# A non-local block in fp32: tile 0's scores between the first theta strips, theta weights first, and two matmuls on ones ahead

## The chip, the cores and the metric

The kernel runs on one core of one Trainium2 chip. The time is device microseconds (us) of the execution, the median of 3 runs. Beside it there is one profiled execution, from which all rows come. Engines: PE is TensorE's matmuls, PEld its weight loads, DVE is VectorE, ACT ScalarE, POOL GpSimd, SP the queue that issues most DMAs; a name such as ACTq is the queue of that engine, where DMAs are issued.

## The reference

A non-local (attention-like) block over an image of 2 x 256 x 80 x 80, so N = 6400 positions per batch, with 128 inner channels. The softmax runs over axis 1, the positions n of theta.

```python
g_x     = proj(x, g_w, g_b)          # b, n, 128
theta_x = proj(x, theta_w, theta_b)  # b, n, 128
phi_x   = proj(x, phi_w, phi_b)      # b, 128, n
f = einsum('bnc,bcm->bnm', theta_x, phi_x)
f_div_C = softmax(f, axis=1)
y = einsum('bnm,bmc->bnc', f_div_C, g_x)
out = proj(y, W_w, W_b) + x
```

## The kernel before, in words

All scores of one key tile are kept on chip. A tile T is 128 positions m (50 tiles a batch, 100 in all). For a tile the kernel projects phi and g from a 128 x 256 piece of x (`project`, lines 401 to 411), multiplies phi with the whole theta (128 x 6400) into 128 x 6400 scores, takes the softmax along the row, and adds the product with g to `y_sum` (128 x 6400). Every fp32 operand of the large products is split into a rounded high part and a remainder (`theta_hi`, `theta_lo`, `phi_hi`, `phi_lo`, and so on), and each product is three matmul passes: hi by lo, lo by hi, hi by hi.

**Theta.** Once per batch theta is made in 8 strips of 800 columns. x comes in blocks of 400 columns (400 KB each) into 6 stage buffers; a strip is two blocks. For a strip PE does 4 matmuls with `w_theta` (L480, plain fp32, which the trace shows as 8 instructions), then ACT writes `theta_hi` (L559) and DVE writes `theta_lo` (L714) from the same PSUM buffer. Only after DVE's write is that buffer free.

**PSUM.** `pair` is two buffers of 1024 columns that are used in turn. Everything that isn't a product with g goes through them in one numbered sequence: theta strips, projections, score steps, output strips. Use n waits until use n - 2 is drained (`await_pair`, L388), and drains are counted by `pair_drained`. The products with g have their own two buffers, `y_pair`.

**Scores.** A tile's 6400 columns are 7 steps of 1024 columns (the last has 256). A step is 6 matmuls into one `pair` buffer (L397); DVE copies it to `scores` and takes the row maximum (L675). After 7 steps DVE reduces the maxima (L698), then ACT does the exponential over the whole row (L533).

**Order.** Period T, written out for each engine by hand, has the 7 score steps of tile T, the products of tile T - 2 between them, and, at step 4 (`PROJ_AT`), the projection of tile T + 1. Periods 0 and 1 have no products. Before period 0 all 8 theta strips of batch 0 stand in a row, with tile 0's projection between strips 3 and 4 in a `y_pair` buffer. phi's chain behind a projection is DVE `phi_full` (L614), ACT `phi_hi` (L511), POOL `phi_lo` (L577), and the first score step waits for it (`phi_ready`). In period 52 the output projection of batch 0 (L422 on PE, L635 on DVE) stands between the score steps.

**Loads.** SP issues x's blocks and the tiles of x; ACT's queue issues `w_theta` first, then the bias of theta, `w_phi`, `w_g`, their biases, `w_out` and its bias.

Of the kernel before, what the change touches and what calls it, by code (L numbers as in the profile page):

```python
# [5 lines left out]
def build_non_local_block(nc, x, g_wT, g_b, theta_wT, theta_b, phi_wT, phi_b, out_wT, out_b, out):  # L6
# [17 lines left out]
    B, C, H, W = x.shape  # L24
    N = H * W
    P = 128
# [13 lines left out]
    USES = STEPS + 1  # L40
# [10 lines left out]
    with ctx:  # L51
# [52 lines left out]
        tile0_projected = sem("tile0_projected")  # L104
        tile0_taken = sem("tile0_taken")
# [47 lines left out]
        FIRST_PROJ = 4  # L153
        WEIGHTS = 6
# [38 lines left out]
        def extra(T):  # L193
            return sum(STRIPS * (T >= b * TILES) + HB * STRIPS * (T > b * TILES + 2) for b in range(1, B))

        def period_base(T, e):

            return STRIPS + USES * T + e

        def theta_base(b):  # L200
            return period_base(b * TILES, extra(b * TILES - 1)) if b else 0

        def theta_use(b, j):
            return theta_base(b) + j

        def outputs_ahead(T, j):

            return 0 if output_in(T) is None else HB * strips_ahead(j)

        def projection(T, e):  # L210

            return period_base(T - 1, e) + PROJ_AT + outputs_ahead(T - 1, PROJ_AT - 1)

        def use(T, j, e):

            late = j >= PROJ_AT and runs(T)[3]
            return period_base(T, e) + j + late + outputs_ahead(T, j)

        def output_use(b, j, o):

            T = (b + 1) * TILES + 2
            if b < B - 1:
                ahead = next(i for i in range(STEPS) if strips_ahead(i) > j)
                return use(T, ahead, extra(T)) - HB * (strips_ahead(ahead) - j) + o

            return period_base(LAST + 1, extra(LAST)) - 1 + HB * j + o

        def buffer(par, idx):

            return (STRIPS + par * USES + idx) % 2  # L230

        def step_buffer(T, par, j):
            return buffer(par, j + (j >= PROJ_AT and runs(T)[3]))

        def schedule(period, theta):
            for b in range(B):
                theta(b)
                for T in range(b * TILES, (b + 1) * TILES):
                    period(T, T % 2, extra(T))
            for T in range(LAST + 1, LAST + 3):  # L240
                period(T, T % 2, extra(LAST))
# [37 lines left out]
        def _(sp):  # L279
# [72 lines left out]
            load_tile(0, 2, 0)  # L352
            load_tile(0, 3, 1)
            for t in range(4, TILES):
                load_tile(0, t, t % 2)
# [30 lines left out]
        def _(pe):  # L386
# [14 lines left out]
            def project(T, par, into, signal):  # L401


                pe.wait_ge(x_tile_in[par], (T - par) * 8 + 16)
# [6 lines left out]
                last.then_inc(signal, 1)  # L411

            def output_strip(b, j):


                pe.wait_ge(y_added, ((b + 1) * TILES - 1) * STEPS + step_of((j + 1) * STRIP - 1) + 1)
# [9 lines left out]
            def period(T, par, e):  # L426
                own, _, products, proj = runs(T)
                for j in range(STEPS):
                    if j == PROJ_AT and proj:
                        await_pair(projection(T + 1, e))  # L430
                        project(T + 1, 1 - par, pair[buffer(par, PROJ_AT)], pair_filled)
                    if output_in(T) is not None:
                        for i in range(strips_ahead(j - 1) if j else 0, strips_ahead(j)):
                            output_strip(output_in(T), i)
                    if own:
                        await_pair(use(T, j, e))
                        if j == 0:

                            pe.wait_ge(phi_ready, T + 1)
                        if isinstance(T, int) and T % TILES == 0:  # L440

                            pe.wait_ge(pair_drained, theta_use(T // TILES, (end(j) - 1) // STRIP) + 1)
                        parts = ((phi_lo[par], theta_hi), (phi_hi[par], theta_lo), (phi_hi[par], theta_hi))
                        product(pair[step_buffer(T, par, j)], parts, j).then_inc(pair_filled, 1)
                    if products:
                        if j == 0:

                            pe.wait_ge(g_ready, T - 1)
                        if is_last(T) and j < VECTOR_STEPS:

                            pe.wait_ge(tail_lo_ready, j + 1)
                        for k, first in lo_chunks(T - 2):
                            if j == first:

                                pe.wait_ge(lo_ready, lo_count(T - 2, k))
                        if since(T, 3) or j >= 2:

                            pe.wait_ge(y_added, (T - 2) * STEPS + j - 1)
# [290 lines left out]
```

## Time and profile before

| | |
|---|---|
| median of 3 runs | 1914.1 us (1913.99 to 1915.1) |
| the profiled execution | 1913.66 us, of it the span of the trace 1911.9 us |
| PE busy | 1896.1 us (99%) |
| DVE, POOL, ACT busy | 1654.8, 1537.1, 1291.8 us |
| start to the first score step of tile 1 | 43.08 us |
| period 1 | 43.08 to 55.06 us |

The times of rows are microseconds from the start of the span. A matmul's own duration includes its way through the array, so matmuls that follow each other overlap; the distance between two starts is what each costs.

### The profile page before, as it was taken

How to read it: one execution, taken by the hardware profiler on the slowest of the kernel's cores; microseconds unless marked ns; L12 is line 12 of the kernel's file. 1: busy time of each engine (PE TensorE's matmuls, PEld its weight loads, DVE VectorE, ACT ScalarE, POOL GpSimd, SP SyncE). 2: the span in 40 equal slices, each digit the busy share in tenths (PEclk: the TensorE clock that was granted, in tenths of full speed). 3: DMA queues.
4: the chain of work that ended last, by engine and by line, in shares of the span. 5: the costliest groups of instructions: out<-in, count | busy, mean ns of one | idle time of the engine just before them, and what ended most of it. 6: DMA issues, size and time to landing. Idle time of an engine off the chain costs nothing.

```text
span 1911.9 us, 23654 instructions
## 1 busy us (share of the span) xinstructions
PE 1896.1 (99%) x8856; PEld 1561.0 (82%) x8856; DVE 1654.8 (87%) x2550; ACT 1291.8 (68%) x918; POOL 1537.1 (80%) x603
## 2 busy tenths in 40 slices
PE   8999999999999999999999999999999999999998
PEld 5888888888888888888777888888888888888885
DVE  4888888888888888888688888888888888888887
ACT  2777777677677677677555767767767767767762
POOL 0888888888888888888466888888888888888883
PEclk9999999999999999999999999999999999999999
DMA  6000000000000000000443000000000000000106
GB/s 212 9 9 7 9 9 6 9 7 9 9 6 9 9 6 9 9 6 9 142 141 96 7 9 6 9 9 6 9 9 7 9 9 7 9 9 6 61 1 223
DMA packets 52784, 54.53 MB, mean 29 GB/s; under 512 B 3520, under 2 KB 50624, under 8 KB 52672
## 3 DMA queue, kind: packets, MB, share of 16 engines
q1 hardware_dynamic: 51136, 52.44, 8.6%
q8 instruction: 71, 1.16, 0.3%
q10 hardware_dynamic: 1536, 0.59, 0.1%
q14 instruction: 41, 0.34, 0.1%
HBM read 39.91 MB, written 13.11 MB: 28 GB/s over the span
## 4 chain that ended last, share of the span: by engine, by line
PE 97%; DMA 1%; DVE 1%; ACT 0%; SPq 0%; issue 0%; DVEq 0%
PE y_pair L397 44%; PE pair L397 44%; PE pair L480 2%; PE pair L409 2%; PE pair L406 2%; PE pair L422 2%; DMA out_dram<-stage 1%; ACT scores L533 0%; DVE scores L675 0%; DMA stage<-in_x_dram 0%; DMA w_theta<-in_theta_wT_dram 0%; DVE y_sum L687 0%; DVE stage L635 0%; DVE probs_lo L644 0%; DVE theta_lo L714 0%
## 5 line engine op out<-in xcount | busy, mean ns | idle before, releaser
L571 POOL TENSOR_TENSOR probs_lo<-scores,probs_hi 128x2048 fp32r<-128x2048 f32 (+2 forms) x399 | 1453.2, 3669 | 100.0 <-ACT probs_hi L508 100.0
L675 DVE TENSOR_SCALAR_CACHE_REDUCE scores<-pair 128x1024 f32<-128x1024 f32 (+1 forms) x700 | 776.4, 1109 | 125.1 <-PE pair L397 66.3
L508 ACT ACTIVATE probs_hi<-scores 128x2048 fp32r<-128x2048 f32 (+2 forms) x400 | 615.2, 1539 | 324.6 <-PE y_pair L397 321.5
L687 DVE TENSOR_TENSOR y_sum<-y_pair,y_sum 128x1024 f32<-128x1024 f32 (+1 forms) x686 | 761.2, 1110 | 79.8 <-PE y_pair L397 3.9
L533 ACT ACTIVATE scores<-scores,neg_max 128x6400 f32<-128x6400 f32 x100 | 565.9, 5659 | 4.1 <-DVE neg_max L698 4.1
L397 PE MATMUL pair<-theta_hi,phi_lo 128*128 128x512 f32 (+1 forms) x1300 | 409.5, 390 | 3.2 <-DVE scores L675 2.4
L397 PE MATMUL y_pair<-probs_hi,g_lo 128*128 128x512 f32 (+1 forms) x1300 | 400.9, 383 | 3.1 <-DVE y_sum L687 2.4
L397 PE MATMUL pair<-theta_lo,phi_hi 128*128 128x512 f32 (+1 forms) x1300 | 400.0, 383 | 0.0
L397 PE MATMUL y_pair<-probs_lo,g_hi 128*128 128x512 f32 (+1 forms) x1300 | 398.8, 382 | 0.0
L397 PE MATMUL y_pair<-probs_hi,g_hi 128*128 128x512 f32 (+1 forms) x1300 | 398.6, 382 | 0.0
L397 PE MATMUL pair<-theta_hi,phi_hi 128*128 128x512 f32 (+1 forms) x1300 | 398.3, 381 | 0.0
L397 PEld LDWEIGHTS y_pair<-probs_hi,g_lo 128*128 128x128 f32 x1300 | 244.0, 188 | 53.2 <-issue 3.2
L397 PEld LDWEIGHTS pair<-theta_lo,phi_hi 128*128 128x128 f32 x1300 | 244.0, 188 | 52.4
L397 PEld LDWEIGHTS pair<-theta_hi,phi_hi 128*128 128x128 f32 x1300 | 244.0, 188 | 49.2
L397 PEld LDWEIGHTS y_pair<-probs_lo,g_hi 128*128 128x128 f32 x1300 | 244.4, 188 | 48.0
L397 PEld LDWEIGHTS y_pair<-probs_hi,g_hi 128*128 128x128 f32 x1300 | 244.5, 188 | 47.9
L397 PEld LDWEIGHTS pair<-theta_hi,phi_lo 128*128 128x128 f32 x1300 | 230.1, 189 | 44.5 <-DVE scores L675 4.8
L577 POOL TENSOR_TENSOR phi_lo<-phi_full,phi_hi 128x128 fp32r<-128x128 f32 x100 | 45.8, 458 | 236.3 <-ACT phi_hi L511 236.3
L520 ACT ACTIVATE g_scaled<-g_full,inv_sum 128x128 f32<-128x128 f32 x100 | 40.5, 405 | 147.4 <-DVE inv_sum L650 147.4
L511 ACT ACTIVATE phi_hi<-phi_full 128x128 fp32r<-128x128 f32 x100 | 31.1, 311 | 73.2 <-DVE phi_full L614 73.2
L406 PEld LDWEIGHTS pair<-x_tile,w_phi 128*128 128x128 f32 x396 | 59.3, 190 | 8.7 <-DVE scores L675 0.4
L409 PE MATMUL pair<-w_g,x_tile 128*128 128x128 f32 x396 | 60.4, 275 | 0.0
(32 smaller groups left out, 596.3 us busy)
## 6 DMA issues: line engine op xcount, KB each, us to landing
stage<-in_x_dram SPq DMA_DIRECT2D x56, 400.0 KB, 4.2
x_tile<-in_x_dram SPq DMA_DIRECT2D x100, 128.0 KB, 2.2
out_dram<-stage SPq DMA_DIRECT2D x24, 400.0 KB, 3.9
scores<-in_x_dram SPq DMA_DIRECT2D x4, 800.0 KB, 5.3
out_dram<-scores SPq DMA_DIRECT2D x4, 800.0 KB, 4.0
w_theta<-in_theta_wT_dram ACTq DMA_DIRECT2D x1, 128.0 KB, 4.3
w_phi<-in_phi_wT_dram ACTq DMA_DIRECT2D x1, 128.0 KB, 5.7
w_g<-in_g_wT_dram ACTq DMA_DIRECT2D x1, 128.0 KB, 6.2
```

Source lines behind the costliest of these rows:

```text
L397: last = nc.tensor.matmul(into[:, at - start(j):at - start(j) + width], stationary[:, :], moving[:, at:at + width], start=i == 0, stop=i = ...
L406: nc.tensor.matmul(into[:, 0:P], w_phi[:, k, :], x_tile[par][:, k, :], start=k == 0, stop=k == KC - 1)
L409: last = nc.tensor.matmul(into[:, BANK:BANK + CI], x_tile[par][:, k, :], w_g[:, k, :], start=k == 0, stop=k == KC - 1)
L422: last = nc.tensor.matmul(halves[n % 2][:, h, :], w_out[:, o * P:(o + 1) * P], y_sum[:, at:at + HALF], start=True, stop=True)
L480: last = nc.tensor.matmul(halves[n % 2][:, h, :], w_theta[:, k, :], stage[:, u % STAGES, k, :], start=k == 0, stop=k == KC - 1)
L508: nc.scalar.activation(chunk(probs_hi, k), chunk(scores[q], k), ACT.Copy).then_inc(hi_ready, 1)
L520: nc.scalar.activation(g_scaled[:, :], g_full[q][:, :], ACT.Copy, scale=inv_sum[q][:, :])
L533: nc.scalar.activation(scores[q][:, :], scores[q][:, :], ACT.Exp, bias=neg_max[q][:, :], accum_out=row_sum[q][:, :]).then_inc(exp_done, 1)
L571: nc.gpsimd.tensor_tensor(probs_lo[:, columns], scores[q][:, columns], probs_hi[:, columns].bitcast(f32), ALU.subtract).then_inc(lo_ready, 1)
L577: nc.gpsimd.tensor_tensor(phi_lo[par][:, :], phi_full[:, :], phi_hi[par][:, :].bitcast(f32), ALU.subtract).then_inc(phi_ready, 1)
L675: nc.vector.tensor_scalar(columns_of(scores[par], j), pair[step_buffer(T, par, j)][:, 0:end(j) - start(j)], 0.0, None, ALU.add, ALU.max, a ...
L687: made = nc.vector.tensor_tensor(columns_of(y_sum, j), products_of, columns_of(y_sum, j), ALU.add)
```

## The change

1. **Order of the start.** One function `walk` gives PE and DVE one order, and numbers the uses of `pair` from it. Tile 0's projection comes after strip 1, into `pair`. Score steps 0 to 4 of tile 0 stand between strips, each as soon as the strips it reads are projected. Tile 1's projection comes after step 4, then steps 5 and 6. Period 0 as a stretch of its own is gone. From period 1 on the order on PE is as before.
2. **ACT** takes `theta_hi` of strips 0 to 2, then tile 0's `phi_hi`, then strips 3 to 7, then tile 1's `phi_hi`.
3. **Loads.** `w_theta` is SP's first DMA. ACT's queue issues the bias of theta, waits until `w_theta` has landed, then issues `w_phi`, `w_g` and their biases. `w_out` and its bias go to the SP queue behind batch 0's blocks. The tile of x for tile 0 stands behind three blocks instead of two, that for tile 1 behind six.
4. **Ones.** DVE sets 512 columns of `scores[1]` to 1.0 first, and PE multiplies them twice (128 x 512, fp32, into a `y_pair` buffer that nothing reads) ahead of the first theta strip.
5. **Period 52.** The reciprocal of a tile's row sum, in DVE's program, stands behind the output strips of step 3 instead of ahead of them.

```diff
-        FIRST_PROJ = 4
-        WEIGHTS = 6
+        FIRST_PROJ = 1
+        SECOND_PROJ = STEPS - 2
+        WEIGHTS = 4
...
+        def strips_before_step(j):
+
+            return sum(i * STRIP < end(j) for i in range(STRIPS))
+
+        def walk(theta, project, score, products, output, close):
+            step = 0
+            for j in range(STRIPS):
+                theta(0, j)
+                if j == FIRST_PROJ:
+                    project(0)
+                while step < SECOND_PROJ and strips_before_step(step) <= j:
+                    score(0, step)
+                    step += 1
+            project(1)
+            for j in range(step, STEPS):
+                score(0, j)
+            close(0)
+            for T in range(1, LAST + 3):
...
+            sp.dma_start(w_theta[:, :, :], theta_wT.rearrange("(k p) c -> p k c", p=P)).then_inc(theta_weights_in, 16)
             load_theta(0, 0)
             load_theta(0, 1)
+            load_theta(0, 2)
             load_tile(0, 0, 0)
+            load_theta(0, 3)
+            load_theta(0, 4)
+            load_theta(0, 5)
             load_tile(0, 1, 1)
-            for i in range(2, BLOCKS):
+            for i in range(STAGES, BLOCKS):
                 load_theta(0, i)
+            sp.dma_start(w_out[:, :], out_wT).then_inc(output_weights_in, 16)
+            sp.dma_start(bias_out[:, :], out_b).then_inc(output_weights_in, 16)
...
+            pe.wait_ge(warm_ready, 1)
+            for _ in range(WARM):
+                nc.tensor.matmul(y_pair[1][:, 0:BANK], scores[1][:, 0:P], scores[1][:, 0:BANK], start=True, stop=True)
+            pe.wait_ge(theta_weights_in, 16)
+            walk(theta, project, score, products, output_strip, close)
...
-            load_weight(w_theta, theta_wT).then_inc(theta_weights_in, 16)
             act.dma_start(bias_theta[:, :], theta_b.rearrange("(p a) -> p a", a=1)).then_inc(theta_bias_in, 16)
+            act.wait_ge(theta_weights_in, 16)
             load_weight(w_phi, phi_wT).then_inc(weights_in, 16)
...
+            for j in range(STRIPS):
+                theta(0, j)
+                if j == FIRST_PROJ + 1:
+                    round_phi(0)
+            round_phi(1)
...
+            nc.vector.memset(scores[1][:, 0:BANK], 1.0).then_inc(warm_ready, 1)
+            dve.wait_ge(theta_bias_in, 16)
+            walk(theta, project, score, products, output_strip, close)
```

PE's program from its start, before. L480 is a strip (4 matmuls each), L406 and L409 the projection, L397 a score step in three pairs:

```order
L480 MATMUL pair<-stage,w_theta 128x400 x16
L406 MATMUL y_pair<-x_tile,w_phi 128x128 x2
L409 MATMUL y_pair<-w_g,x_tile 128x128 x2
L480 MATMUL pair<-stage,w_theta 128x400 x16
L397 MATMUL pair<-theta_hi,phi_lo 128x512 x2
L397 MATMUL pair<-theta_lo,phi_hi 128x512 x2
L397 MATMUL pair<-theta_hi,phi_hi 128x512 x2
```

The same of the change, from the two matmuls on ones to strip 4 (L497 ones, L487 strips, L427 and L430 the projection, L414 score steps):

```order
L497 MATMUL y_pair<-scores 128x512 x2
L487 MATMUL pair<-stage,w_theta 128x400 x8
L427 MATMUL pair<-x_tile,w_phi 128x128 x2
L430 MATMUL pair<-w_g,x_tile 128x128 x2
L487 MATMUL pair<-stage,w_theta 128x400 x4
L414 MATMUL pair<-theta_hi,phi_lo 128x512 x2
L414 MATMUL pair<-theta_lo,phi_hi 128x512 x2
L414 MATMUL pair<-theta_hi,phi_hi 128x512 x2
L487 MATMUL pair<-stage,w_theta 128x400 x4
L414 MATMUL pair<-theta_hi,phi_lo 128x512 x2
L414 MATMUL pair<-theta_lo,phi_hi 128x512 x2
L414 MATMUL pair<-theta_hi,phi_hi 128x512 x2
```

After strips 0 and 1 and the projection, PE has strip 2, step 0, strip 3, step 1. It goes on with strip 4, step 2, strips 5 and 6, step 3, strip 7, step 4, tile 1's projection, steps 5 and 6.

DVE's program from its start, before (L714 is `theta_lo`, L675 drains a score step, L698 the maximum over the row):

```order
L714 SCALAR_TENSOR_TENSOR theta_lo<-pair,bias_theta,theta_hi 128x800 x4
L610 TENSOR_TENSOR g_full<-y_pair,bias_g 128x128
L614 TENSOR_SCALAR phi_full<-y_pair,bias_phi 128x128
L714 SCALAR_TENSOR_TENSOR theta_lo<-pair,bias_theta,theta_hi 128x800 x4
L675 TENSOR_SCALAR scores,step_max<-pair 128x1024 x4
L610 TENSOR_TENSOR g_full<-pair,bias_g 128x128
L614 TENSOR_SCALAR phi_full<-pair,bias_phi 128x128
L675 TENSOR_SCALAR scores,step_max<-pair 128x1024 x2
L675 TENSOR_SCALAR scores,step_max<-pair 128x256
L698 TENSOR_REDUCE neg_max<-step_max 128x1
```

And of the change, the end of that stretch, from strips 5 and 6 on (L713 is `theta_lo`, L680 a score step):

```order
L713 SCALAR_TENSOR_TENSOR theta_lo<-pair,bias_theta,theta_hi 128x800 x2
L680 TENSOR_SCALAR scores,step_max<-pair 128x1024
L713 SCALAR_TENSOR_TENSOR theta_lo<-pair,bias_theta,theta_hi 128x800
L680 TENSOR_SCALAR scores,step_max<-pair 128x1024
L628 TENSOR_TENSOR g_full<-pair,bias_g 128x128
L632 TENSOR_SCALAR phi_full<-pair,bias_phi 128x128
L680 TENSOR_SCALAR scores,step_max<-pair 128x1024
L680 TENSOR_SCALAR scores,step_max<-pair 128x256
L706 TENSOR_REDUCE neg_max<-step_max 128x1
```

Step 4's drain now stands between `theta_lo` of strip 7 and tile 1's projection.

## Rows read from the trace of the kernel before

**Rows 1.** The page: PE's busy time; the clock in 40 slices.

```profile
PE 1896.1 (99%) x8856; PEld 1561.0 (82%) x8856; DVE 1654.8 (87%) x2550; ACT 1291.8 (68%) x918; POOL 1537.1 (80%) x603
PEclk9999999999999999999999999999999999999999
```

**Rows 2.** The chain that ended last, first 80 us: start, length, what.

```profile
0.74 4.25 DMA w_theta<-in_theta_wT_dram
...
5.03 13.99 PE pair L480 x32
...
19.46 0.45 PE y_pair L409 x4
19.91 10.76 PE pair L480 x32
...
58.08 1.36 PE pair L397 x6
...
72.62 0.35 PE pair L397 x3
```

**Rows 3.** Timeline of PEld, 5 to 12 us: start, length, instruction.

```profile
5.86 0.34 PEld L480 LDWEIGHTS pair<-stage,w_theta 128*128 128x128 f32 x1 [0.33 <-issue]
...
10.53 0.34 PEld L480 LDWEIGHTS pair<-stage,w_theta 128*128 128x128 f32 x1 [0.33 <-issue]
11.13 0.53 PEld L480 LDWEIGHTS pair<-stage,w_theta 128*128 128x128 f32 x2 [0.27 <-issue]
```

**Rows 4.** Timeline of ACT, 2 to 24 us.

```profile
5.25 1.28 ACT L550 ACT_TABLE_LOAD   x1 [5.25 <-issue]
...
13.69 0.93 ACT L559 ACTIVATE theta_hi<-pair,bias_theta 128x800 fp32r<-128x800 f32 x1 [1.98 <-PE pair L480]
...
22.64 0.93 ACT L559 ACTIVATE theta_hi<-pair,bias_theta 128x800 fp32r<-128x800 f32 x1 [2.65 <-PE pair L480]
23.46 0.30 ACT L511 ACTIVATE phi_hi<-phi_full 128x128 fp32r<-128x128 f32 x1
```

**Rows 5.** Timeline of all engines, 23 to 44 us, in order of time.

```profile
23.84 0.46 POOL L577 TENSOR_TENSOR phi_lo<-phi_full,phi_hi 128x128 fp32r<-128x128 f32 x1 [23.40 <-ACT phi_hi L511]
...
30.70 0.93 ACT L559 ACTIVATE theta_hi<-pair,bias_theta 128x800 fp32r<-128x800 f32 x1 [1.76 <-PE pair L480]
...
31.66 1.05 DVE L714 SCALAR_TENSOR_TENSOR theta_lo<-pair,bias_theta,theta_hi 128x800 fp32r<-128x800 f32 x1 [1.64 <-ACT theta_hi L559]
...
32.76 0.30 PEld L397 LDWEIGHTS pair<-theta_hi,phi_lo 128*128 128x128 f32 x2 [1.15 <-DVE theta_lo L714]
...
34.26 0.61 PE L397 MATMUL pair<-theta_hi,phi_lo 128*128 128x512 f32 x2
34.46 1.22 DVE L675 TENSOR_SCALAR_CACHE_REDUCE scores<-pair 128x1024 f32<-128x1024 f32 x1 [0.61 <-PE pair L397]
...
35.75 0.73 PE L397 MATMUL pair<-theta_hi,phi_lo 128*128 128x512 f32 x2
...
43.08 0.73 PE L397 MATMUL pair<-theta_hi,phi_lo 128*128 128x512 f32 x2 [0.74 <-DVE scores L675]
```

**Rows 6.** DMAs: issues in 2.8 to 3.9 us, by size and time to landing.

```profile
stage<-in_x_dram SPq DMA_DIRECT2D x1, 400.0 KB, 8.5
bias_g<-in_g_b_dram ACTq DMA_DIRECT2D x1, 64.0 KB, 6.9
```

**Rows 7.** Stretches: length, busy time of each engine, clock, DMA share, GB/s.

```profile
0.00:4.00 4.00, 0.00 (x0) 0.00 (x0) 0.00 (x0) 0.00 (x0) 0.20 (x4) 1.00 0.48 129
4.00:10.00 6.00, 4.97 (x8) 2.66 (x9) 0.00 (x0) 1.49 (x2) 0.00 (x0) 1.00 0.97 299
10.00:10.50 0.50, 0.50 (x2) 0.20 (x1) 0.00 (x0) 0.00 (x0) 0.00 (x0) 1.00 0.97 326
```

**Rows 8.** Period 52, timelines of ACT and DVE (998 to 1008 us).

```profile
998.25 0.40 ACT L520 ACTIVATE g_scaled<-g_full,inv_sum 128x128 f32<-128x128 f32 x1 [11.43 <-DVE inv_sum L650]
...
1006.77 0.28 DVE L610 TENSOR_TENSOR g_full<-pair,bias_g 128x128 f32<-128x128 f32 x1
```

More of the change, by code:

```diff
@@ new lines, in build_non_local_block, with number, projection @@
+        pair_use = {}
+        def number(*key):
+            pair_use[key] = len(pair_use)
+        walk(theta=lambda b, j: number("theta", b, j),
+             project=lambda T: number("project", T),
+             score=lambda T, j: number("score", T, j),
+             products=lambda U, j: None,
+             output=lambda b, j: [number("output", b, j, o) for o in range(HB)],
+             close=lambda T: None)
+        def theta_use(b, j):
+            return pair_use["theta", b, j]
+        def projection(T):
+            return pair_use["project", T]
@@ L243, in y_buffer, with use @@
+        def use(T, j):
+            return pair_use["score", T, j]
+        def output_use(b, j, o):
+            return pair_use["output", b, j, o]
         def y_buffer(par, j):
@@ L424, in output_strip @@
                     last.then_inc(pair_filled, 1)
[L426 to L458, printed above, removed]
-                        parts = ((g_lo[par], probs_hi), (g_hi[par], probs_lo), (g_hi[par], probs_hi))
-                        product(y_pair[y_buffer(par, j)], parts, j).then_inc(y_filled, 1)
-                    if is_last(T):
-                        for i in range(strips_after(j - 1) if j else 0, strips_after(j)):
-                            output_strip(B - 1, i)
@@ L485, in _, with score @@
-            schedule(period, theta)
+            def score(T, j):
+                par, n = T % 2, use(T, j)
+                await_pair(n)
+                if j == 0:
+                    pe.wait_ge(phi_ready, T + 1)
+                if T % TILES == 0:
+                    pe.wait_ge(pair_drained, theta_use(T // TILES, (end(j) - 1) // STRIP) + 1)
+                parts = ((phi_lo[par], theta_hi), (phi_hi[par], theta_lo), (phi_hi[par], theta_hi))
+                product(pair[n % 2], parts, j).then_inc(pair_filled, 1)
@@ new lines, in invert_sum, with score @@
+            def invert_sum(U):
+                dve.wait_ge(exp_done, U + 1)
+                nc.vector.reciprocal(inv_sum[U % 2][:, :], row_sum[U % 2][:, :]).then_inc(inv_ready, 1)
+            def score(T, j):
+                par, n = T % 2, use(T, j)
+                if j == RECIP_AT and T >= 1:
+                    invert_sum(T - 1)
+                dve.wait_ge(pair_filled, n + 1)
+                if T >= 2 and chunk_of(j) is not None:
+                    dve.wait_ge(lo_ready, (T - 2) * CHUNKS + chunk_of(j) + 1)
+                nc.vector.tensor_scalar(columns_of(scores[par], j), pair[n % 2][:, 0:end(j) - start(j)],
+                                        0.0, None, ALU.add, ALU.max,
+                                        accum_out=step_max[par][:, j:j + 1]).then_inc(pair_drained, 1)
```

262 lines of the change are left out of this document (116 added, 146 removed).

## The prediction

> **What bounds the kernel now.** I read the page first: PE is busy 99% of the span, at the full clock in every slice by the record [rows 1]. So from period 2 on nothing but PE's own work counts, and there the change leaves PE's order as it is. What it can move is the start, and there I read the chain, then the timelines of the single engines. The chain goes from the landing of `w_theta` at 4.99 us into PE, which then works through 8 strips and a projection without a break until about 30.5 us; a strip costs 10.76 / 4 = 2.69 us there [rows 2]. Then the chain leaves PE: ACT's `theta_hi`, DVE's `theta_lo`, and only at 32.76 does step 1 of tile 0 start [rows 5]. Period 1 begins at 43.08 [rows 5]. The change is judged by where this point goes, since all that follows hangs on it in the same way: step 5, step 6, maximum, exponential.
>
> Two things in the start are to be seen. First, PE begins cold although the granted clock reads 1.00: between 5.86 and 10.53 there are 7 distances of weight loads of 0.667 us each, while from 11.13 on 32 instructions take 10.76 us, 0.336 each [rows 3, 2]. That is the 1.2 GHz level against 2.4 for 11.13 - 5.03 = 6.1 us, and it costs half of it, 3.05 us. PE stood idle before. Second, x arrives hardly faster than PE takes it: 299 GB/s in 4 to 10 us [rows 7], and block 3, issued at 3.38, lands 8.5 us later, at 11.9 [rows 6], when PE is just about to want it (10.36 + one cold instruction + three warm ones = 12.0).
>
> **Prices.** A strip 2.68 us, a full score step 1.36, the short one 0.35, a projection 2 x 0.45 = 0.89 [rows 2]. How long a `pair` buffer is held: the drain starts 0.20 after PE goes on to the next work (34.26 to 34.46), 0.25 for a strip; ACT starts on strip 7 at 30.70 and PE may go on at 32.76 [rows 5]. So a strip's buffer is free 2.06 + 0.25 = 2.31 us after PE leaves it, a step's (34.26 to 35.75) 1.49 us. PE after a wait is slow for one pair of matmuls: 0.73 against 0.61 [rows 5], 0.13 us each time. With phi: `phi_hi` ends and POOL's `phi_lo` is done at 24.30, 1.66 after `theta_hi` started at 22.64 [rows 4, 5].
>
> **The order of the start, step by step.** All from E1, where PE leaves strip 1. Before, E1 is 13.69 - 0.25 = 13.44 [rows 4], so period 1 starts 29.64 us behind it. Work in this is 6 strips 16.08, two projections 1.78, scores 6 x 1.36 + 0.35 = 8.51, together 26.37; waits are 3.27.
>
> The work is the same in the change. Its waits:
> - Strip 2 is use 3 of `pair` and needs strip 1's buffer. Between them is only the projection, so 2.31 - 0.89 = 1.42.
> - Step 0 needs `phi_lo` of tile 0. ACT has `theta_hi` of strip 2 ahead of `phi_hi`, so nothing of phi is done until strip 2 is through: 0.25 + 1.66 + 0.05 = 1.96 of wait behind strip 2. Behind it on PE stand strip 3 and all the rest. Before, this chain lay under the strips 4 to 7.
> - Strip 3 and step 1 find their buffers free (3.4 after strip 2; 2.7 after step 0).
> - Strips 4, 5 and 7 and tile 1's projection each need the strip that is one step back. Only a step of 1.36 lies between: 2.31 - 1.36 = 0.95, four times, 3.80. Strip 6 follows strip 5 and needs step 2's buffer: free.
> - Step 5 needs step 4's. DVE takes step 4 only behind strip 7's `theta_lo`, and is done 2.27 + 1.29 = 3.56 after strip 7; PE is there at 2.31 + 0.13 + 0.89 = 3.33: 0.2.
> - Step 0 of tile 1 needs step 5's: 1.49 - 0.35 = 1.14, as before (it is in the 3.27).
> - Seven of these waits end with a slow pair of 0.13: 0.9.
>
> The sum is 1.42 + 1.96 + 3.80 + 0.2 + 1.14 + 0.9 = 9.4, against 3.27: **6.1 us more**, so period 1 starts 35.8 behind E1. Its bounds: without any slow pair 5.2; with a slow pair at double the price 7.0.
>
> **What the early part gives.** DVE's memset has no row; between POOL's tiny one of 0.1 and half of a 1024-column step, 0.6, PE may start on the ones at 0.9 to 1.4 us. Two matmuls of 512 columns are 4 instructions of 0.667 x 512 / 400 = 0.85 cold, 3.4 us: done by 4.3 to 4.8. `w_theta` is then in (4.99 before with half the data of block 0 beside it; now it is alone in front), block 0 is issued 0.45 later than before and lands between 4.7 and 5.2. I put the first strip at 4.8. If the cold stretch lasts 6.1 us of work as before, it ends at 7.4, four instructions of strip 0 are cold, the other four warm: strip 0 ends at 4.8 + 2.67 + 1.33 = 8.8, strip 1's first half at 10.1. Its second half needs block 3. Ahead of it and with it were 2.49 MB before (w_theta, four blocks, two tiles of x, w_phi, w_g, bias_g, w_out); now `w_out` and tile 1's piece are behind it, 2.23 MB. The old record reaches 0.52 MB by 4 us and 2.31 MB by 10 us, 2.47 at 10.5 [rows 7]: block 3 landed 1.4 us behind its last byte, so now at 9.7 + 1.4 = 11.1. PE waits one microsecond for it, and E1 = 11.1 + 1.34 = 12.4, **1.0 us earlier** than before. The clock's gain is thus mostly taken by the loads. Bounds: warm from the first strip and no wait for loads 4.8 + 5.36 = 10.2, so 3.3 gained; cold until 11.13 as before 13.8, so 0.4 lost.
>
> **What costs nothing, and its cover.** w_phi, w_g and the biases are issued at 4.0 to 6.1 and by 6.9 for `bias_g` [rows 6] land by 12.5; tile 0's projection could wait 1.4 us beyond E1 unharmed, since strip 2 waits anyway. ACT has its table load (1.28, [rows 4]) after four issues, done at about 7.7, and is first wanted at 8.8. Period 52: the reciprocal moves behind two output strips, which are 16 fp32 instructions of 0.336, 5.4 us. ACT's g_scaled goes from 998.25 to about 1003.7 and g_hi ends near 1004.4; DVE's g_full, which needs it, comes at 1006.77 [rows 8]. That cover is 2.4 us; were it gone, DVE would be late by what is missing, and PE behind it. I take zero.
>
> **Sum.** 6.1 - 1.0 = +5.1 us. The profiled execution took 1913.66 us, of it 1911.9 the span, and 1.8 around it that stays; it becomes 1918.8. The median is 0.4 above that execution: **1919.2 us**, 0.27% slower. About 0.2% (3.8 us) is what a measurement of this kernel can tell from no change.
>
> **The rivals.**
> - *Interleaving hides the waits: faster.* The strips are bound by PE and the loads, the old period 0 waits for DVE (from 32.76 to 43.08 PE has 8 us of work). Mixed, DVE's drains of steps could lie under strips, all 3.27 us of waits go, and with the 1.0 of the start it is 4.3 us faster: 1909.8. For it: DVE's step drains do get covered in this order. Against it: the mix puts a strip's drain, 2.31 through two engines, under one step of 1.36. It decides at a drain of 1.36 or less; the rows have 2.31. The Trainium skill has this as a rule: "Perfetto Trace Analysis", section "Optimization Strategy", says that where the most contended engine changes from regime to regime, performance may be improved by interleaving the regimes; by it the time would be the 1909.8 just worked out.
> - *Early gain larger, waits at their lower bound: no change to be told.* Loads run ahead without `w_out` and E1 is 11.4 or less: 2.0 gained or more, 5.2 to 6.1 lost: +2 to +3.8, 1916.1 to 1917.9. For it: 326 GB/s in the half microsecond from 10 us on. Against: 299 over the six before [rows 7].
> - *The clock falls again.* Waits of 1.4 and 2.0 us follow closely; the longest idle time of the weight loads in the old start was 1.15 [rows 5]. Another stretch like the first would cost 3.05: 1922.2.
>
> **Chances.** Forecast 0.66, clock falls 0.07, small loss 0.2, faster 0.07. The slower cases are 0.73, same 0.20, faster 0.07. Range: down to 1916.0 (the lower bounds of both terms) and up to 1921.5 (7.0 lost, nothing gained); outside lie most of the faster case and the falling clock.
>
> **What would show it.** Period 1 begins at about 48.2 instead of 43.08. PE idle ahead of strip 2 by 1.4 for `theta_lo`, of step 0 by about 2.0 for POOL's `phi_lo`, of strips 4, 5, 7 and the second projection by 0.95 for `theta_lo`. ACT's `theta_hi` of strip 1 starts near 12.65. From period 1 to the end the length is as before. It is wrong if a strip's buffer is free sooner than 2.3 us, if `phi_hi` isn't held behind strip 2, or if strip 0 starts and warms up so early, with loads that follow, that E1 is near 10.

## The result: 0.28% slower

| | before | with the change |
|---|---|---|
| median of the runs | 1914.41 us (8 runs) | 1920.35 us (8 runs) |
| lowest to highest | 1913.49 to 1918.34 | 1918.71 to 1921.29 |
| profiled execution, span | 1913.66, 1911.9 | 1921.29, 1919.5 |
| granted clock, mean | 1.00 | 0.998 |

The ratio is 1.0028, with an interval of 1.0019 to 1.0038. 1919.2 was forecast, with a range of 1916.0 to 1921.5.

The two profiles differ by 1919.5 - 1911.9 = 7.6 us of span. First the page of the changed kernel, against [rows 1]: PE is busy 5.4 us longer. By stretches, 2.4 of them lie in the start, where the added instructions on ones take 3.8 and the strips take less than before, 1.6 in period 52 and 1.4 behind it. This profiled execution is the slowest of the eight, 0.94 us above their median, while that of the kernel before was 0.75 below its own; the medians differ by 5.94 us, not by 7.6.

```profile
PE 1901.5 (99%) x8860; PEld 1563.0 (81%) x8860; DVE 1654.8 (86%) x2551; ACT 1291.7 (67%) x918; POOL 1537.8 (80%) x603
PEclk9999999999999999999999999999999999999999
```

The timeline of PE in the first 47 us, changed kernel (start, length, instruction, and in brackets the idle time ahead of it with what ended it):

```profile
1.45 3.78 PE L497 MATMUL y_pair<-scores 128*128 128x512 f32 x4 [1.45 <-DVE scores L717]
5.18 6.18 PE L487 MATMUL pair<-stage,w_theta 128*128 128x400 f32 x16
12.34 0.71 PE L427 MATMUL pair<-x_tile,w_phi 128*128 128x128 f32 x4 [0.98 <-DMA bias_g<-in_g_b_dram]
...
13.46 2.95 PE L487 MATMUL pair<-stage,w_theta 128*128 128x400 f32 x8
18.22 0.70 PE L414 MATMUL pair<-theta_hi,phi_lo 128*128 128x512 f32 x2 [1.80 <-issue]
...
24.64 2.95 PE L487 MATMUL pair<-stage,w_theta 128*128 128x400 f32 x8 [0.74 <-DVE theta_lo L713]
...
29.69 5.64 PE L487 MATMUL pair<-stage,w_theta 128*128 128x400 f32 x16 [0.71 <-DVE theta_lo L713]
...
37.44 2.95 PE L487 MATMUL pair<-stage,w_theta 128*128 128x400 f32 x8 [0.72 <-DVE theta_lo L713]
...
42.50 0.71 PE L427 MATMUL pair<-x_tile,w_phi 128*128 128x128 f32 x4 [0.72 <-DVE theta_lo L713]
...
46.62 0.73 PE L414 MATMUL pair<-theta_hi,phi_lo 128*128 128x512 f32 x2 [0.98 <-DVE scores L680]
```

Period 1 begins at 46.62 instead of 43.08 [rows 5]: 3.54 us later. Ahead of strips 4, 5 and 7 and of tile 1's projection, each of which comes right behind a step, PE now waits for `theta_lo`. Strip 3 also comes behind a step and starts without a wait (19.68), since step 0 itself was late by 1.80 us; strip 6 comes behind strip 5 and has none either. Ahead of tile 0's projection PE waits 0.98 us for `bias_g`. From one strip to the next with a step between them PE takes 29.69 - 24.64 = 5.05 us there, of which 2.68 + 1.36 = 4.04 is work. The brackets show 0.71 of the missing 1.01, since the modelled end of the last matmul runs some 0.3 past the point where PE could have gone on.

The timeline of ACT in the same stretch gives E1, with the 0.25 of the prediction, as 11.40 - 0.25 = 11.15, and the order of `theta_hi` of strip 2 and `phi_hi`:

```profile
8.45 0.93 ACT L562 ACTIVATE theta_hi<-pair,bias_theta 128x800 fp32r<-128x800 f32 x1 [1.46 <-PE pair L487]
11.40 0.93 ACT L562 ACTIVATE theta_hi<-pair,bias_theta 128x800 fp32r<-128x800 f32 x1 [2.02 <-PE pair L487]
16.46 0.93 ACT L562 ACTIVATE theta_hi<-pair,bias_theta 128x800 fp32r<-128x800 f32 x1 [4.13 <-PE pair L487]
17.28 0.30 ACT L525 ACTIVATE phi_hi<-phi_full 128x128 fp32r<-128x128 f32 x1
```

So the path behind E1 is 46.62 - 11.15 = 35.47 us long; before it was 43.08 - 13.44 = 29.64. **5.83 us are lost by the order and 2.29 gained ahead of it.** The gain comes from both sources. Strip 0 takes 8.20 - 5.18 = 3.02 us, so about one of its eight instructions is at the 1.2 GHz level and not all eight (0.336 more for each). And the loads run faster, as the stretches of the changed kernel say (length, busy time by engine, clock, DMA share, GB/s), against 299 in [rows 7]:

```profile
4.00:10.00 6.00, 6.00 (x15) 2.65 (x14) 0.50 (x1) 2.41 (x3) 0.00 (x0) 1.00 1.07 352
```

From period 1 to period 52, the one in which the second half of the rows is stored and loaded, nothing differs: from 46.62 to the maximum at 981.83 are 935.21 us, before from 43.08 to 978.29 also 935.21. Period 52 itself, maximum to maximum, took 1019.57 - 978.29 = 41.28 us before and takes 1026.44 - 981.83 = 44.61 now: **3.33 us more**, which I had put at zero. The chain of work there, before:

```profile
981.38 3.23 DMA out_dram<-stage
...
985.04 5.87 DMA out_dram<-stage
...
991.36 5.18 DMA out_dram<-stage
...
1002.55 1.66 PE pair L397 x6
1004.20 1.39 PE y_pair L397 x6
1005.59 0.45 PE pair L406 x4
```

and with the change:

```profile
984.92 3.23 DMA out_dram<-stage
...
988.59 7.29 DMA out_dram<-stage
...
996.32 5.45 DMA out_dram<-stage
...
1007.84 1.70 PE pair L414 x6
1009.54 2.56 PE y_pair L414 x6
1012.10 0.81 PE pair L427 x4
```

The chain runs through stores whose buffers the next loads want. A store that took 5.87 us now takes 7.29. What follows on it is late, DVE waits for the load, and PE for DVE (timelines of DVE and of PE, changed kernel):

```profile
1006.74 2.01 DVE L653 SCALAR_TENSOR_TENSOR stage<-pair,bias_out,stage 128x800 f32<-128x800 f32 x2 [2.51 <-DMA stage<-in_x_dram]
```

```profile
1007.84 0.73 PE L414 MATMUL pair<-theta_hi,phi_lo 128*128 128x512 f32 x2 [1.79 <-DVE stage L653]
```

Shifted by the 3.54 of the start, PE would have been at this place at 1002.55 + 3.54 = 1006.09: it is 1.75 late. The other 1.58 is the clock: `y_pair` costs 2.56 for 1.39, the projection 0.81 for 0.45. (These are the 1.6 us of busy time in this period.) The granted clock says the same, in the stretches (columns as above):

```profile
1005.00:1010.00 5.00, 3.21 (x12) 2.07 (x11) 2.50 (x4) 1.15 (x3) 0.38 (x1) 0.93 0.96 275
1010.00:1015.00 5.00, 5.00 (x19) 3.81 (x19) 2.74 (x6) 1.65 (x2) 0.72 (x3) 0.73 0.95 284
1015.00:1020.00 5.00, 5.00 (x20) 3.36 (x19) 4.15 (x5) 0.92 (x1) 4.36 (x1) 1.00 0.98 321
```

The rest of the span is 893.06 us after 892.33, 0.73 more; its clock is 0.83 in one stretch of the end, where it was 1.00 before:

```profile
1880.00:1890.00 10.00, 8.26 (x26) 5.43 (x25) 8.28 (x9) 4.18 (x3) 8.70 (x3) 0.83 0.29 111
```

The 0.73 don't come from the change. PE has a wait of 1.74 us in this place in the kernel before too, first before, then with the change:

```profile
1875.73 0.70 PE L397 MATMUL y_pair<-probs_hi,g_lo 128*128 128x512 f32 x2 [1.74 <-DVE y_sum L687]
1882.58 0.71 PE L414 MATMUL y_pair<-probs_hi,g_lo 128*128 128x512 f32 x2 [1.74 <-DVE y_sum L696]
```

All 13 profiles of this document have this wait, 1.73 or 1.74 us. The clock fell behind it in 4 of them (the change, ones in halves, four buffers, and the first of the last three kernels below), and their rest is 893.0 to 893.1 us; in the other 9 it stayed at 1.00, and the rest is 892.3.

3.54 + 3.33 + 0.73 is the 7.6 of the two profiles. Of these only the first term was forecast, and 1.58 + 0.73 = 2.31 are the granted clock of one execution. Over the eight executions of the change the mean granted clock goes from 0.998 to 1.0, with spans of 1919.5 to 1916.9.

### The profile page after: what moved, and what is told of

It is laid out like the page before. It is cut to its first block, busy times and chain, and to the rows that moved or that the text cites. A ratio compares the mean times of both kernels' runs of the same rounds, so it can differ in the third digit from the quotient of the medians.

```text
span 1919.5 us, 23663 instructions
## 1 busy us (share of the span) xinstructions
PE 1901.5 (99%) x8860; PEld 1563.0 (81%) x8860; DVE 1654.8 (86%) x2551; ACT 1291.7 (67%) x918; POOL 1537.8 (80%) x603
## 4 chain that ended last, share of the span: by engine, by line
PE 97%; DMA 2%; DVE 1%; ACT 0%; issue 0%; ACTq 0%; SPq 0%; DVEq 0%
PE y_pair L414 44%; PE pair L414 44%; PE pair L427 2%; PE pair L430 2%; PE pair L487 2%; PE pair L445 2%; DMA out_dram<-stage 1%; DMA bias_g<-in_g_b_dram 0%; ACT scores L547 0%; DMA stage<-in_x_dram 0%; DVE theta_lo L713 0%; DVE scores L680 0%; ACT theta_hi L562 0%; DVE y_sum L696 0%; DVE stage L653 0%
## 5 line engine op out<-in xcount | busy, mean ns | idle before, releaser
L680 DVE TENSOR_SCALAR_CACHE_REDUCE scores<-pair 128x1024 f32<-128x1024 f32 (+1 forms) x700 | 776.1, 1109 | 125.4 <-PE pair L414 66.7
L414 PE MATMUL pair<-theta_hi,phi_lo 128*128 128x512 f32 (+1 forms) x1300 | 410.2, 390 | 5.8 <-DVE scores L680 2.2
L414 PE MATMUL y_pair<-probs_hi,g_lo 128*128 128x512 f32 (+1 forms) x1300 | 401.8, 384 | 2.4 <-DVE y_sum L696 2.4
L414 PE MATMUL pair<-theta_lo,phi_hi 128*128 128x512 f32 (+1 forms) x1300 | 400.0, 383 | 0.0
L414 PE MATMUL y_pair<-probs_lo,g_hi 128*128 128x512 f32 (+1 forms) x1300 | 399.9, 383 | 0.0
L414 PE MATMUL y_pair<-probs_hi,g_hi 128*128 128x512 f32 (+1 forms) x1300 | 399.5, 382 | 0.0
L414 PE MATMUL pair<-theta_hi,phi_hi 128*128 128x512 f32 (+1 forms) x1300 | 398.4, 381 | 0.0
L414 PEld LDWEIGHTS y_pair<-probs_hi,g_lo 128*128 128x128 f32 x1300 | 244.3, 188 | 52.7 <-issue 3.2
L414 PEld LDWEIGHTS pair<-theta_lo,phi_hi 128*128 128x128 f32 x1300 | 244.0, 188 | 52.4
L414 PEld LDWEIGHTS y_pair<-probs_lo,g_hi 128*128 128x128 f32 x1300 | 245.1, 189 | 48.3
L414 PEld LDWEIGHTS y_pair<-probs_hi,g_hi 128*128 128x128 f32 x1300 | 245.2, 189 | 48.2
L414 PEld LDWEIGHTS pair<-theta_hi,phi_hi 128*128 128x128 f32 x1300 | 244.0, 188 | 49.2
L414 PEld LDWEIGHTS pair<-theta_hi,phi_lo 128*128 128x128 f32 x1300 | 230.1, 189 | 47.3 <-DVE stage L653 5.1
L427 PEld LDWEIGHTS pair<-x_tile,w_phi 128*128 128x128 f32 x400 | 60.3, 192 | 11.4 <-DMA bias_g<-in_g_b_dram 1.6
L427 PE MATMUL pair<-x_tile,w_phi 128*128 128x128 f32 x400 | 61.4, 276 | 1.7 <-DMA bias_g<-in_g_b_dram 1.0
```

What stands on the lines that cost most here:

```text
L414: last = nc.tensor.matmul(into[:, at - start(j):at - start(j) + width], stationary[:, :], moving[:, at:at + width], start=i == 0, stop=i = ...
L427: nc.tensor.matmul(into[:, 0:P], w_phi[:, k, :], x_tile[par][:, k, :], start=k == 0, stop=k == KC - 1)
L680: nc.vector.tensor_scalar(columns_of(scores[par], j), pair[n % 2][:, 0:end(j) - start(j)], 0.0, None, ALU.add, ALU.max, accum_out=step_max ...
```

## The experiments

In the expectations theory A is the prediction's (the order makes PE wait for buffers and for `phi_lo`), B its counterpart (the order is free, the time goes elsewhere), and P came up with the second set: the ones displace PE's loading of its own code, which then meets a store in period 52. All times of period 1 are those of the profiled execution. The ratios are against the kernel before, run again along with each set of experiments; its median was 1914.63, 1914.20 and 1915.38 us in the three sets, so medians of different sets, or of a set and the first result, don't tell a difference of 1 us.

**The two halves of the change, each alone.** The order alone: the changed kernel with the old places of the loads and no ones.

```
-            sp.dma_start(w_theta[:, :, :], ...).then_inc(theta_weights_in, 16)
...
-            nc.vector.memset(scores[1][:, 0:BANK], 1.0).then_inc(warm_ready, 1)
...
+            load_weight(w_theta, theta_wT).then_inc(theta_weights_in, 16)
...
+            act.dma_start(w_out[:, :], out_wT).then_inc(weights_in, 16)
```

> The new order of the start alone: w_theta first on ACT's queue, the x blocks and the other weights as before, no ones. Theory A (the order makes PE wait for buffers and for phi_lo): PE leaves strip 1 at 13.4 us as before, period 1 begins 35.5 us later, at 48.9, and the time is 5.8 us above the kernel before, near 1920.2. Theory B (the order costs nothing and the loads or the ones cost the time): period 1 at about 43, 1914.4. Theory C (interleaving hides waits, and something else costs): below 1914.

Measured: 1919.76 us, ratio 1.0032 (1.0019 to 1.0044); period 1 at 48.77, E1 at 13.29, so 35.48 between them. That is the changed kernel's number to 0.01 and 5.84 over the old one, and its span of 1917.4 is 5.5 over the old: the order's price is shown by itself. PE's timeline has the waits in their predicted places:

```profile
15.61 2.95 PE L476 MATMUL pair<-stage,w_theta 128*128 128x400 f32 x8 [1.21 <-DVE theta_lo L701]
20.36 0.70 PE L405 MATMUL pair<-theta_hi,phi_lo 128*128 128x512 f32 x2 [1.79 <-issue]
26.78 2.95 PE L476 MATMUL pair<-stage,w_theta 128*128 128x400 f32 x8 [0.72 <-DVE theta_lo L701]
```

Period 52 is 41.11 here, with the reciprocal moved just as in the change: that move costs nothing.

The early part alone: the kernel before with the new loads, the memset and the ones.

> The old order of the start with the new loads and the ones. Theory A: PE leaves strip 1 at about 11.2 us, then 29.6 us as before, period 1 at 40.8, 2.3 us under the kernel before, near 1912.1. Theory B: as slow as the change, near 1920. If later blocks of x become the bound, period 1 begins between 41 and 43 and the time is 1912 to 1914.

Measured: 1914.19, ratio 0.9998 (0.9990 to 1.0007). E1 comes at 10.81, 2.6 us earlier, but strip 2 then finds its block not landed (0.56 of wait) and period 1 starts at 41.68, 1.4 earlier. Period 52 took 43.00, 1.7 longer, and ate it. The 1912.1 expected was missed by 2.1 us; the other case of the expectation, later blocks of x as the bound, has the start right (41 to 43) and the time but for 0.2. By the median the early part bought nothing.

**Ones and loads apart.** The changed kernel without ones:

```
-            for _ in range(WARM):
-                nc.tensor.matmul(y_pair[1][:, 0:BANK], scores[1][:, 0:P], scores[1][:, 0:BANK], start=True, stop=True)
```

> The change without the memset and the two matmuls on ones. Theory A: the first strip starts at 5.0 (block 0), is cold for 6.1 us, PE leaves strip 1 at 13.4 instead of 11.15, period 1 begins 2.3 us later than in the change, at 48.9, time 2.3 above the change, near 1922.6. If the ones give nothing (loads bound the first two strips, as the prediction had it in part): within 1 us of the change.

Measured: 1918.96, ratio 1.0029 (1.0018 to 1.0040). E1 at 12.14 and period 1 at 47.62: the ones give 1.0 us of the 2.3, the loads 1.3. Yet this kernel is no slower than the changed one (1.4 less by the median, and 1.0029 for 1.0028 by the ratio), where 1922.6, 2.3 more, were expected. Its period 52 took 41.88, not 44.61. This turned the question to that period.

The kernel before with the ones alone, the loads as they were:

> The kernel before with the memset and the two matmuls on ones, loads and order as before. Start: the strips begin at 5.0 as before and warm up sooner, but block 3 lands at 11.9 as before; PE leaves strip 1 at 13.2, not earlier than 0.3 us before the old 13.44, period 1 at 42.8 to 43.1. Theory P: the code load lies 8 us into period 52, the third store takes 5.2 us instead of 3.2, PE waits there for 1.8 us, and the time is 1 to 3.5 us above the kernel before, 1915.5 to 1918. If the late store has to do with the new loads and not with the ones: 1914.4 or less.

Measured: 1915.94, ratio 1.0010 (1.0001 to 1.0019). Strip 0 is through early, then PE stands twice for x, and period 1 starts at 43.07, where it did before:

```profile
9.63 1.61 PE L486 MATMUL pair<-stage,w_theta 128*128 128x400 f32 x4 [1.35 <-DMA stage<-in_x_dram]
12.03 6.98 PE L486 MATMUL pair<-stage,w_theta 128*128 128x400 f32 x20 [0.79 <-DMA stage<-in_x_dram]
```

The ones are worth nothing without the loads, and the period 52 of this kernel, too, is 1.5 us longer.

**What the order's waits are made of.** `phi_hi` ahead of `theta_hi` of strip 2 on ACT:

```
-                if j == FIRST_PROJ + 1:
+                if j == FIRST_PROJ:
```

> The change with one line moved on ACT: phi_hi of tile 0 ahead of theta_hi of strip 2. Theory A: step 0 no longer waits 2.0 us for phi_lo, period 1 begins at 44.5 instead of 46.6, time 2.1 under the change, near 1918.2. If that wait is only exchanged for another: the time of the change.

Measured: 1918.35, ratio 1.0022 (1.0013 to 1.0031). The wait of 1.80 ahead of step 0 is gone, but the stretch behind E1 is only 1.05 shorter, 34.42: strip 3 now waits 0.72 for its buffer, which step 0's delay had covered. A wait taken away uncovered the next, and I had expected twice as much. That the median comes near the 1918.2 expected is luck: it is 2.0 below the change's, which the 1.05 of this path doesn't account for.

Then tile 0's projection and score steps in `y_pair`'s two buffers, which stand idle until period 1, so that strips keep `pair` to themselves:

```
+                kind = "y_pair" if key in (("project", 0), *(("score", 0, j) for j in range(STEPS))) else "pair"
...
-                if since(n, 2):
-                    pe.wait_ge(pair_drained, n - 1)
+                if placed[n][1] is not None:
+                    pe.wait_ge(pair_drained, placed[n][1] + 1)
```

> The change with phi_hi of tile 0 ahead of theta_hi of strip 2, and tile 0's projection and score steps written to the two y_pair buffers, which nothing else needs before period 2; strips stay in pair. Theory A (a strip's drain of 2.3 us under one step of 1.36 is what the order costs): the waits for theta_lo go, PE works on from the landing of bias_g at 12.3 us, 26.4 us of work and 0.3 of the rest, period 1 at about 39, 4 us under the kernel before: 1910.5, plus up to 2.5 if period 52 has its late store. Theory B (mixing strips and steps is slow for another reason): period 1 at 43 or later, 1914 or more.

Measured: 1914.27, ratio 1.0000 (0.9991 to 1.0009). Period 1 starts at 40.35, 29.65 behind E1 (10.70) where it was 34.42, and no strip waits for `theta_lo`: ACT's `theta_hi` of strips 2 to 5 come 4.06 to 4.07 apart, a strip and a step (4.04) with almost nothing between. The first three:

```profile
16.76 0.93 ACT L582 ACTIVATE theta_hi<-pair,bias_theta 128x800 fp32r<-128x800 f32 x1 [1.73 <-PE pair L507]
20.83 0.93 ACT L582 ACTIVATE theta_hi<-pair,bias_theta 128x800 fp32r<-128x800 f32 x1 [3.14 <-PE pair L507]
24.89 0.93 ACT L582 ACTIVATE theta_hi<-pair,bias_theta 128x800 fp32r<-128x800 f32 x1 [3.13 <-PE pair L507]
```

So the cost was the two buffers, not the interleaving. Expected were period 1 at about 39 and 1910.5 us, or up to 1913.0 with a late store: the start came 1.3 later, since PE goes on from `bias_g` at 12.87 instead of 12.3 and waits 0.50 us for `phi_lo` ahead of period 1, and the median is 1.3 above the upper figure. Of the 2.73 us that period 1 is ahead of the old kernel, 2.25 are left at period 52 (its maximum comes at 976.04 against 978.29): from period 1 on exponential, reciprocal and DVE's drains are a chain of their own. Period 52 took 43.32 and took most of the rest, 2.04.

**Period 52.** The view of the DMAs has a queue for code, q8, with 71 packets of 16 KB in the run. In the changed kernel one of them falls 9 us behind the maximum of period 52, into the store that is late (DMAs of 990 to 991 us: queue, packets, MB, share of 16 engines):

```profile
q1 hardware_dynamic: 254, 0.38, 102.8%
q8 instruction: 1, 0.02, 5.9%
```

Before, it fell one microsecond ahead of that maximum. In the table it stands against the rest for each profile, by the start of the stretch of 1 us that holds it. "Store" is the time from the issue of the fourth store of the period to the next load, which waits until the third store has freed its buffer. Then come the waits of DVE for a load and of PE for DVE, and the mean granted clock of the period.

| kernel | code load, from the maximum | store | DVE's wait | PE's wait | clock | period 52 |
|---|---|---|---|---|---|---|
| before | -1 | 3.2 | 0.8 | 0 | 1.00 | 41.28 |
| order alone | -1 | 3.3 | 0.6 | 0 | 1.00 | 41.11 |
| change without ones | -1 | 3.4 | 1.4 | 0.69 | 1.00 | 41.88 |
| change, ones in halves | -6 | 3.4 | 1.2 | 0.50 | 1.00 | 41.78 |
| the change | +9 | 5.2 | 2.5 | 1.79 | 0.96 | 44.61 |
| early part alone | +9 | 5.2 | 2.5 | 1.78 | 1.00 | 43.00 |
| ones alone | +9 | 5.2 | 2.3 | 1.54 | 1.00 | 42.82 |
| `phi_hi` first | +9 | 5.2 | 3.0 | 2.29 | 0.96 | 45.09 |
| four buffers | +8 | 5.1 | 2.8 | 2.06 | 1.00 | 43.32 |

The length of the period is that of the kernel before, plus PE's wait, plus some 1.5 us where the clock fell. The two are not the same thing: with the early part alone PE waits as long as with the change, and the clock stays where it was (wait of PE, and the stretches in which the change had 0.93 and less):

```profile
1002.92 0.73 PE L407 MATMUL pair<-theta_hi,phi_lo 128*128 128x512 f32 x2 [1.78 <-DVE stage L649]
```

```profile
1000.00:1005.00 5.00, 3.22 (x13) 2.09 (x12) 2.40 (x3) 0.00 (x0) 0.00 (x0) 1.00 1.00 278
1005.00:1010.00 5.00, 5.00 (x24) 3.33 (x23) 4.02 (x7) 0.31 (x1) 1.92 (x2) 1.00 1.02 297
```

So of the 3.33 us of the change 1.75 go with the late store, and 1.58 with a clock that another execution with the same wait kept. A second queue of code, q14, has its one packet of the period 31 us or more behind the maximum in every kernel, too late for these stores.

The fourth row is a test of it: the same columns of ones in twice as many instructions, which PE works through in the same 3.78 us.

```
-            for _ in range(WARM):
-                nc.tensor.matmul(y_pair[1][:, 0:BANK], scores[1][:, 0:P], scores[1][:, 0:BANK], start=True, stop=True)
+            for _ in range(2 * WARM):
+                nc.tensor.matmul(y_pair[1][:, 0:BANK // 2], scores[1][:, 0:P], scores[1][:, 0:BANK // 2],
+                                 start=True, stop=True)
```

> The change with four matmuls on ones of 256 columns instead of two of 512: the same time on PE, two more matmuls in its code. The start as in the change (period 1 at 46.6, or up to 0.8 later with a longer cold stretch). Theory P: what counts is where the code load falls; if it is still 8 us into period 52 the store takes 5.2 us again and the time is about 1920; if it moved away, 3.2 and about 1918.

Measured: the code load is at -6, the third store on time (the fourth issued at 988.81, the next load at 992.24), and period 52 lasts 41.78, 2.8 less than the change's. Of these 1.3 are PE's wait, 0.50 for 1.79, and the rest is the clock, which did not fall here. The span is 1916.8 for 1919.5. The median is 1919.51, ratio 1.0028 (1.0018 to 1.0037), the ratio of the change itself: the gain is one of the profiles, and the medians don't show it.

**A version that beats both.** Four buffers, the first projection behind strip 2, no ones:

```
-        FIRST_PROJ = 1
+        FIRST_PROJ = 2
...
-                while step < SECOND_PROJ and strips_before_step(step) <= j:
+                while step < SECOND_PROJ and strips_before_step(step) <= j and j > FIRST_PROJ:
```

> As e5_four_buffers, without the ones, with tile 0's projection behind strip 2 instead of strip 1 and steps 0 and 1 behind strip 3. PE leaves strip 1 at 12.1 and doesn't wait for bias_g; period 1 at 12.1 + 26.4 + 0.5 = 39.0. Theory P (two matmuls on ones shift PE's code loading in period 52 into the way of a store): none here, so the third store of period 52 is followed by its load after 3.2 to 3.4 us, period 52 is 41.1 to 41.9 us long, and the time is near 1910.3. Against theory P, if the late store is chance: 5.2 us as likely as not.

Measured: 1912.66, ratio 0.9991 (0.9982 to 0.9999), period 1 at 40.16, 1.2 later than expected, and 2.4 us above the 1910.3. Period 52 took 45.36, with a PE wait of 2.52 and a clock of 0.96: there are no ones in this kernel, yet the code load stands at +3 and now delays the *first* load (7.0 behind the maximum, 5.3 before). The late store thus goes with the place of the load and not with the ones, and "none here" in the expectation was wrong.

With tile 1's projection moved behind strip 7, ahead of step 4 of tile 0:

```
+                if j == STRIPS - 1:
+                    project(1)
```

> As e6_best, with tile 1's projection directly behind strip 7, ahead of step 4, so that phi_lo of tile 1 is ready before period 1. Period 1 at 39.5 instead of 40.2, period 2 some 2.7 to 3 us earlier than in the kernel before. Theory P (the code load's place in period 52): with the load outside the first three stores (1 us ahead of the period, or earlier) period 52 is 41.1 to 41.9 us long and the time 1911.4; with it 3 to 9 us into the period 42.8 to 45.4 and 1912.5 to 1914.

Measured: 1912.34, ratio 0.9984 (0.9975 to 0.9993), code load at +3, period 52 of 46.91 at a clock of 0.93. This profile is the slowest of the kernel's twelve executions, 5.2 us above their median. The same with ones as in the change:

> As f1_best with the two matmuls of 512 columns on ones. The start 0.5 to 1 us earlier than f1_best. Where its code load falls can't be said ahead; theory P: outside the stores 1910.8, in their way 1912 to 1914, and the third store's 3.2 or 5.2 us goes with it.

Measured: 1913.60, ratio 0.9989 (0.9981 to 0.9998), code load at +4, period 52 of 45.62 at a clock of 0.96, also the slowest of its eleven. And with ones in halves:

> As f2_best_ones with four matmuls of 256 columns instead of two of 512: the same time on PE, so the same start; only the code is two matmuls longer. Theory P: a difference to f2_best_ones of more than 1 us goes with another place of the code load in period 52; without theory P the two are the same time.

Measured: **1910.73, ratio 0.9976 (0.9967 to 0.9985)**. The code load is at -5, period 52 is 41.43 long at a clock of 1.00, and PE waits 0.2 in it. Period 1 starts at 38.94 for 38.38 with the whole ones, yet the median is 2.9 us lower, in the same set: here the medians show the difference too. In the chain its stores take 5.64 and 5.62 us, near what they took before the change, and PE is at this place 8.3 us earlier than in the changed kernel:

```profile
981.88 5.64 DMA out_dram<-stage
...
987.96 5.62 DMA out_dram<-stage
...
999.54 1.65 PE pair L435 x6
1001.19 1.39 PE y_pair L435 x6
1002.58 0.44 PE pair L448 x4
```

## Why the prediction came out as it did

**The order's price: right.** 6.1 us were worked out, 5.83 measured, and 5.84 with the order alone. By its parts: strip 2 starts 13.46 - 11.15 = 2.31 behind E1, as said, but by another wait: PE stands 0.98 ahead of the projection, for `bias_g`, and not 1.4 ahead of strip 2 for `theta_lo`. The two ended together here, as the cover of 1.4 us for the projection was just enough; with the order alone the 1.21 ahead of strip 2 are there. Step 0's wait is 1.80 for the 1.96 said; POOL's `phi_lo` is not named in the row, which says "issue", but with `phi_hi` moved the wait goes, so it was this. Each of the four waits of 0.95 with its slow pair of 0.13 was to be 1.08, and is 1.01. The last wait, for step 5's buffer, is 46.62 - 45.48 = 1.14, as said.

**The early part: mis-sized.** The term "1.0 us earlier" is 2.3. What failed in it is the landing of block 3 at 11.1: it was issued at 3.28 and landed 6.4 later, at 9.7, so that E1 is 9.7 + 1.34 + 0.1 and not 12.4. I had carried the old 299 GB/s over, though the loads behind it were lighter, and it was 352. The cold part was also shorter, strip 0 ending at 8.2 and not 8.8. The case "early gain larger" had the size right (2.0 or more gained, E1 at 11.4 or less), but put the time at 1916.1 to 1917.9. Without what follows its time would have been met at its upper end: 1914.4 + 3.5 = 1917.9.

**"From period 1 to the end as before": failed.** It holds to the hundredth up to period 52, and fails there by 3.33 us and at the end by 0.73. The step that failed is that period 52 was put at zero for the reciprocal's sake alone; 1.75 us of wait for a late load came instead, and 2.3 us of clock in both places. I had looked at period 52 only for the reciprocal, which indeed costs nothing. I had not asked how near PE was there to waiting for the loads. The kernel before was at that edge: DVE waited 0.8 us for a load there and PE not at all. A store that is 2 us late goes through to PE almost in full, 1.75. The order of the period is unchanged, so nothing in it could be read as touched; the late store comes where the code load falls among the stores.

**The clock.** The rival "the clock falls again" expected this in the start, from waits of 1.4 and 2.0 us. There the clock did not fall. It fell in period 52, behind 1.79 us of PE idle, for 1.6 us of cost, half the 3.05 of that rival, and again near the end, behind 1.74 us, for 0.7. Neither fall is settled by the length of the wait: behind 1.80 us in the start of the same execution, and behind 1.78 and 2.06 us in period 52 of other kernels, the clock stayed.

**The sum.** The profiled execution was to take 1918.8 us and took 1921.29, 2.5 more: the start came out 1.6 better than forecast (3.54 for 5.1), and period 52 with the end 4.1 worse. That 1919.2 is only 1.15 below the measured median is luck in part: two misses of opposite sign, and a profiled execution that was taken to lie 0.4 below the median and lies 0.9 above it.

**The rival that interleaving hides the waits: refuted for two buffers, true for four.** Here two kernels divide it: 35.48 us behind E1 with two buffers, against 40.35 - 10.70 = 29.65 with four and 1.96 us of wait for `bias_g` among them. The point from which it was to decide, a drain no longer than the work between, is what the four buffers bring about in another way. The Trainium skill ("Perfetto Trace Analysis", section "Optimization Strategy") says that interleaving regimes with different busiest engines may improve performance; these runs agree where a strip's buffer has two steps and a strip of time to be drained (2.31 in 5.40), and speak against it where it has the step alone (2.31 in 1.36).

**What stays open.** Why a few instructions more or less on PE shift its code load by up to 15 us (-6 with four more than in the change, which is at +9, and -1 with four fewer) was not found. That the load and the late store go together is shown: in all 5 profiles with it at -6 to -1 period 52 lasts 41.1 to 41.9 us, in all 8 with it at +3 to +9 it lasts 42.8 to 46.9, and in the two pairs that differ only in the form of the ones it changes with that form, 44.61 to 41.78 and 45.62 to 41.43 (the clock has some 1.5 us of each). That the packet is the cause of the delay, and how 16 KB cost a store 2 us, was not measured by itself. Each kernel has one profile, so whether the packet falls in the same place in every execution is not known. The ratio of the change did not move with the ones in halves; that the change's profile was its slowest execution accounts for part of the 2.7 us between the two spans. Why the clock falls behind some waits and not behind others of the same length is open too.

## What to carry over

Before two kinds of work are interleaved on an engine, set the time that a result's buffer stays occupied against the work that lies between its two uses; if that is shorter, the engine waits each time, and the remedy is another buffer, not another order. A gain at the start is kept only if the next bound has slack: look for every place where an engine is within a microsecond of waiting for a transfer. When a change of instruction count moves time in a stretch that it doesn't touch, look at the queue that loads code. And before the profile of one execution is explained to the last tenth, see where it stands among the others of its kernel: here it was the slowest of eight, and its clock had fallen twice.

## What the runs showed of the hardware

- The loading of code shows among the DMAs: one packet of 16 KB at 990 us, beside stores and loads at some 400 GB/s, goes with a store that frees its buffer 2 us later (5.2 instead of 3.2 us behind the issue of the next one). The Trainium skill ("DMA: Bandwidth & Descriptors", section "Issuing engines are not separate DMA queues") says that transfers issued by ScalarE, SyncE and GpSimd run on the same 16 DMA engines and interleave; the view of 990 to 991 us counts the code's queue, at 5.9%, in the same 16 engines' time as q1 at 102.8%.
- The clock can fall behind a short wait in the middle of a busy kernel: 1.79 us of idle PE, then 0.93 and 0.73 granted in the stretches of 5 us around and behind it, and matmul pairs at 0.85 instead of 0.46 us. It does not do so each time: with 1.78 us in the same place of another kernel it stayed at 1.00, and behind a wait of 1.73 or 1.74 us that all 13 profiles have it fell in 4.
- The cold stretch at the start varies between executions with the same beginning: in `theta_hi` of strip 0 it shows as 8.45 with the change and 9.23 with `phi_hi` first, which starts alike, and as 9.84 with the order alone against 10.78 before. A start is not to be judged to better than about 0.9 us by one profile.
